# Second scan stage: decay in PSUM, the whole input product and one chunk of the output product on GpSimd, both spread rows copied by ScalarE

### What does this kernel compute?

```python
xc = jax.nn.silu(xc)                                # B x T x 384
params = xc @ w_xproj
B_coef = params[..., :16]
C_coef = params[..., 16:32]
dt = jax.nn.softplus(log_dt @ w_dt + b_dt)
A = -jnp.exp(A_log)                                 # 384 x 16
A_bar = jnp.exp(dt[..., None] * A)
Bu = dt[..., None] * B_coef[:, :, None, :] * xc[..., None]

def step(hst, inp):
    Ab, bu, c = inp
    hst = Ab * hst + bu
    return (hst, jnp.einsum('bds,bs->bd', hst, c))

_, ys = jax.lax.scan(step, h0, (A_bar, Bu, C_coef))  # time first
y = jnp.swapaxes(ys, 0, 1)
y = y + xc * D_skip
y = y * jax.nn.silu(z)
x = residual + y @ w_out
```

### What does the change do?

The scan stage is rearranged. The decay is written by ScalarE to PSUM (two buffers of two banks) and read from there by the scan. The input product of all three chunks, dt xc once a group, and the third chunk of the output product are made by GpSimd; VectorE keeps the scan, the first two chunks of the output product and the gate. ScalarE copies both spread rows (B and C), each from a PSUM bank of its own, and moves the result of a group from PSUM to `dst`. The output products get four buffers instead of two. The skip term xc D becomes three matmuls (five pieces) with a diagonal matrix, ahead of the sum of the products in the same banks; the residual copy is added by an identity matmul behind Wout. The results reuse the banks of the sum. The separate add block is gone: GpSimd adds each group to the running sum.

```diff
-def mamba_scan_block(nc, m, w, load, xc, gate, dt, coef, rates, dst):
...
-    C, OWN = DI // 128, 1
-    s = carve(m.scratch[:], {f"{k}{j}": (128, (C, N), F32) for j in range(2) for k in ("a", "b", "h", "y")}
-              | {f"c{j}": (128, (1, N), F32) for j in range(2)}
-              | {"pick": (96, (32,), BF16), "dtx": (128, (C, N), F32),
+def mamba_scan_block(nc, m, w, load, xc, gate, dt, coef, rates, dst, total):
+    C, W, YS, OWN = DI // 128, DI // 128 * N, 4, 2
+    s = carve(m.scratch[:], {f"{k}{j}": (128, (C, N), F32) for j in range(2) for k in ("b", "h")}
+              | {f"y{j}": (128, (W,), F32) for j in range(YS)}
+              | {f"{k}{j}": (128, (1, N), F32) for j in range(2) for k in ("bc", "cc")}
+              | {"pick": (96, (32,), BF16), "skip": (128, (C, 128), F32), "dtx": (128, (C, N), F32),
                  "gated": (128, (C, N), F32)})
...
+    banks = lambda k: flat(m.psum[:, k:k + 2, :])
+    a = [banks(2 * j)[:, 0:W] for j in range(2)]
+    acc = banks(4)[:, 0:W]
+    by_chunk = lambda t: t.rearrange("p (c t) -> p c t", c=C)
...
@@ -1894,153 +1900,223 @@
...
+            pe.wait_ge(S["skip"], C)
+            def spread_b(g, n):
+                pe.wait_ge(S["copied"], STATES * g + n + 1)
+                nc.tensor.matmul(m.psum[:, 6, 0:N], s["pick"][:, n:n + 1].broadcast_to([96, 128]),
+                                 coef[:, span(g, N)], start=True, stop=True).then_inc(S["spread_b"], 1)
+            def spread_c(g, n):
+                pe.wait_ge(S["y"], STATES * g + n + 2)
+                pe.wait_ge(S["c_copied"], STATES * g + n + 1)
+                nc.tensor.matmul(m.psum[:, 7, 0:N], s["pick"][:, STATES + n:STATES + n + 1].broadcast_to([96, 128]),
+                                 coef[:, span(g, N)], start=True, stop=True).then_inc(S["spread_c"], 1)
+            def skip(g, first):
+                if not first:
+                    pe.wait_ge(S["moved"], 2 * g)
+                for c in range(C):
+                    for at, end in ((0, 512), (512, W)):
+                        lo, hi = max(at, c * N), min(end, c * N + N)
+                        if lo < hi:
+                            nc.tensor.matmul(acc[:, lo:hi], s["skip"][:, c, :],
+                                             xc[:, c, bass.ds(g * N + (lo - c * N), hi - lo)],
+                                             start=lo == at, stop=False)
+            def add(g, q):
+                pe.wait_ge(S["y"], STATES * g + q + 3)
+                pe.wait_ge(S["pool_y"], STATES * g + q + 3)
+                for lo, hi in ((0, 512), (512, W)):
+                    last = nc.tensor.matmul(acc[:, lo:hi], m.identity[:], s[f"y{q % YS}"][:, lo:hi],
+                                            start=False, stop=q == STATES - 1)
+                last.then_inc(S["sum"], 1)
             def out(g, c):
                 if c == 0:
                     pe.wait_ge(S["gated"], g + 1)
...
+                    nc.tensor.matmul(m.psum[0:P, 4 + c, 0:N], w["Wout"][:, k, c * P:c * P + P],
+                                     s["gated"][:, k, :], start=k == 0, stop=False)
+                nc.tensor.matmul(m.psum[0:P, 4 + c, 0:N], m.identity[0:P, 0:P], dst[:, c, span(g, N)],
+                                 start=False, stop=True).then_inc(S["out"], 1)
+            def group(i, first, final):
+                for q in range(STATES):
+                    if q == 1 and not first:
+                        out(i - 1, 0)
+                    spread_c(i, q)
+                    if q + 3 < STATES:
+                        spread_b(i, q + 3)
+                    elif not final:
+                        spread_b(i + 1, q + 3 - STATES)
                     if q == 0 and not first:
-                        pe.wait_ge(S["skip"], C * i)
-                    for c in range(C):
-                        last = nc.tensor.matmul(m.psum[:, 4 + c, 0:N], m.identity[:], s[f"y{q % 2}"][:, c, :],
-                                                start=q == 0, stop=q == STATES - 1)
-                    last.then_inc(S["sum"], 1)
-                spread(0)
-                spread(1)
-                if not first:
-                    out(i - 1, 0)
-                for q in range(STATES):
-                    if q + 2 < STATES:
-                        spread(q + 2)
-                    add(q)
-                    if q == 0 and not first:
+                        add(i - 1, STATES - 1)
+                    if q == 1 and not first:
                         out(i - 1, 1)
-            group(0, True)
-            with pe.Fori(1, GROUPS) as i:
-                group(i, False)
+                    if q == 2:
+                        skip(i, first)
+                        add(i, 0)
+                    if q == 3:
+                        add(i, 1)
+                    if q == 4:
+                        add(i, 2)
+                    if q >= 4:
+                        add(i, q - 1)
+            for n in range(3):
+                spread_b(0, n)
+            group(0, True, False)
+            with pe.Fori(1, GROUPS - 1) as i:
+                group(i, False, False)
+            group(GROUPS - 1, False, True)
+            add(GROUPS - 1, STATES - 1)
...
-            act.sem_inc(S["a"], 2)
+            act.sem_inc(S["copied"], 1)
+            act.sem_inc(S["c_copied"], 1)
             act.wait_ge(S["zero"], 2)
...
+            def move(g, c):
+                act.wait_ge(S["out"], 2 * g + c + 1)
+                own_wait(act, S["act_turn"])
+                nc.scalar.activation(dst[:, c, span(g, N)], m.psum[0:P, 4 + c, 0:N], ACT.Copy).then_inc(S["moved"], 1)
+            def copy_c(g, q):
+                act.wait_ge(S["spread_c"], STATES * g + q + 1)
+                act.wait_ge(S["pool_y"], STATES * g + q + 1)
+                nc.scalar.activation(s[f"cc{q % 2}"][:, 0, :], m.psum[:, 7, 0:N], ACT.Copy).then_inc(S["c_copied"], 1)
+            def group(i, first):
                 for q in range(STATES):
...
+                    at = STATES * i + q
+                    act.wait_ge(S["spread_b"], at + 1)
+                    act.wait_ge(S["b"], at + 1)
+                    nc.scalar.activation(s[f"bc{q % 2}"][:, 0, :], m.psum[:, 6, 0:N], ACT.Copy).then_inc(S["copied"], 1)
+                    if q in (4, 5) and not first:
+                        move(i - 1, q - 4)
+                    act.wait_ge(S["scan"], at + 1)
                     own_wait(act, S["act_turn"])
                     for c in range(C):
-                        last = nc.scalar.activation(bl(s[f"a{q % 2}"][:, c, :])[:, :, 1:L],
+                        last = nc.scalar.activation(bl(a[q % 2][:, c * N:c * N + N])[:, :, 1:L],
...
                                                     ACT.Exp, scale=rates[:, c, q:q + 1])
                     last.then_inc(S["a"], 1)
...
+                    if q >= 2:
+                        copy_c(i, q - 2)
+                    elif not first:
+                        copy_c(i - 1, STATES + q - 2)
+            group(0, True)
+            with act.Fori(1, GROUPS) as i:
+                group(i, False)
+            for q in range(STATES - 2, STATES):
+                copy_c(GROUPS - 1, q)
+            for c in range(2):
+                move(GROUPS - 1, c)
...
         def _(pool):
+            pool.sem_inc(S["b"], 2)
             pool.sem_inc(S["pool_y"], 2)
...
+            def product(g, q, spare):
+                pool.wait_ge(S["c_copied"], STATES * g + q + 2)
+                pool.wait_ge(S["scan"], STATES * g + q + 3)
+                if spare:
+                    pool.wait_ge(S["sum"], STATES * g + q - YS + 1)
+                nc.gpsimd.tensor_tensor(by_chunk(s[f"y{q % YS}"])[:, OWN:C, :], s[f"h{q % 2}"][:, OWN:C, :],
+                                        s[f"cc{q % 2}"].broadcast_to([128, C - OWN, N]), ALU.mult
+                                        ).then_inc(S["pool_y"], 1)
+            def add(g):
+                pool.wait_ge(S["moved"], 2 * g + 2)
+                own_wait(pool, S["pool_turn"])
+                h = total[:, :, span(g, N)]
+                nc.gpsimd.tensor_tensor(h, dst[:, :, span(g, N)], h, ALU.add).then_inc(S["total"], 1)
+            def group(i, first):
+                pool.wait_ge(S["b"], STATES * i + 2)
+                own_wait(pool, S["pool_turn"])
+                nc.gpsimd.tensor_tensor(s["dtx"], dt[:, :, span(i, N)], xc[:, :, span(i, N)],
+                                        ALU.mult).then_inc(S["dtx"], 1)
+                pool.wait_ge(S["dtx"], i + 1)
...
+                    at = STATES * i + q
+                    pool.wait_ge(S["copied"], at + 2)
+                    pool.wait_ge(S["scan"], at + 1)
+                    nc.gpsimd.tensor_tensor(s[f"b{q % 2}"], s["dtx"], s[f"bc{q % 2}"].broadcast_to([128, C, N]),
+                                            ALU.mult).then_inc(S["b"], 1)
+                    if q >= 2:
+                        product(i, q - 2, not first or q - 2 >= YS)
+                    elif not first:
```

(127 more changed lines are left out.)

### What did one profiled run look like?

How to read it: one execution, slowest core, us unless ns; L and a number is a source line. 1 busy time by engine, 2 the same in 40 slices (tenths; PEclk the granted TensorE clock), 3 DMA queues, 4 the chain that set the end, 5 groups by cost and what they waited for, 6 DMA issues and landing times. The chain is left out here.

```text
span 3584.5 us, 42818 instructions
## 1 busy us (share of the span) xinstructions
PE 2559.9 (71%) x11238; PEld 1722.9 (48%) x11238; DVE 1679.7 (47%) x3174; ACT 993.6 (28%) x2108; POOL 651.4 (18%) x731
## 2 busy tenths in 40 slices
PE   7873888898899798698665555518999321678864
PEld 4642666653455476355333333317777221357632
DVE  2456444313899623206599999621111386111143
ACT  1242111134333322324644444312222010112201
POOL 0001000100000010000033333241111457112273
PEclk9776666697899899898799999759999655889986
DMA  4133000111000020000000000005454100024386
GB/s 171 40 124 109 0 0 0 48 44 69 0 0 0 27 80 6 17 0 8 3 1 0 0 0 0 6 29 168 155 168 138 48 21 11 0 89 155 116 65 62
DMA packets 78104, 177.50 MB, mean 50 GB/s; under 512 B 31603, under 2 KB 48706, under 8 KB 74114
## 3 DMA queue, kind: packets, MB, share of 16 engines
q1 hardware_dynamic: 57728, 147.86, 12.2%
q0 software_dynamic: 14720, 21.63, 4.9%
q10 hardware_dynamic: 5600, 7.38, 0.6%
HBM read 125.05 MB, written 51.77 MB: 49 GB/s over the span
## 5 line engine op out<-in xcount | busy, mean ns | idle before, releaser
L2663 DVE TENSOR_TENSOR scratch<-scratch,psum 128x384 f32<-128x384 f32 (+1 forms) x128 | 71.0, 554 | 521.4 <-ACT scratch L2637 521.4
L1972 POOL TENSOR_TENSOR scratch<-scratch 128x576 f32<-128x576 f32 x128 | 180.2, 1408 | 661.1 <-DVE scratch L2024 646.0
L2024 DVE TENSOR_TENSOR_SCAN scratch<-scratch 128x864 f32<-128x864 f32 x128 | 262.2, 2049 | 0.7
L1183 PE MATMUL psum<-scratch,weights 128*96 128x288 f32 x768 | 240.1, 438 | 20.2 <-DVE scratch L1249 20.2
L2588 PE MATMUL psum<-scratch,full 128*128 128x192 f32 (+1 forms) x1024 | 210.4, 351 | 46.2 <-ACT scratch L2628 27.6
L1925 PE MATMUL psum<-scratch,identity 128*128 128x288 f32 x768 | 216.5, 419 | 24.3 <-POOL scratch L1972 24.3
L1955 ACT ACTIVATE scratch<-full,rates 128x280 f32 x384 | 174.8, 518 | 124.3 <-DVE scratch L2024 121.6
L2588 PEld LDWEIGHTS psum<-scratch,full 128*128 128x128 f32 (+1 forms) x1024 | 170.9, 195 | 76.5 <-issue 76.5
L452 PE MATMUL psum<-full,weights 96*116 x384 | 136.5, 519 | 82.7 <-DVEq L480 41.7
L2555 POOL DMA_INDIRECT scratch<-rows,scratch x100 | 91.1, 911 | 554.9 <-DMA scratch<-tokens 517.0
L1925 PEld LDWEIGHTS psum<-scratch,identity 128*128 128x128 f32 x768 | 142.5, 197 | 64.3 <-issue 16.2
(11 more groups left out here) (399 smaller groups left out, 4744.4 us busy)
## 6 DMA issues: line engine op xcount, KB each, us to landing
y<-zeros SPq DMA_DIRECT2D x30, 1152.0 KB, 6.9
full<-a_w SPq DMA_DIRECT2D x28, 1152.0 KB, 4.9
full<-a_w SPq DMA_DIRECT2D x28, 576.0 KB
full<-f_Wgu SPq DMA_DIRECT2D x22, 696.0 KB, 4.2
full<-f_W SPq DMA_DIRECT2D x16, 576.0 KB, 4.1
full<-f_Wdown SPq DMA_DIRECT2D x22, 348.0 KB
y<-scratch ACTq DMA_DIRECT2D x50, 144.0 KB, 3.9
scratch<-patches SPq DMA_DIRECT2D x8, 864.0 KB, 4.4
```

The lines of the kernel that those rows point to most:

```text
L1183: last = nc.tensor.matmul(m.psum[0:P, 6 + c, 0:N], w["Wout"][:, q, c * P:c * P + P], s[f"y{q % 2}"], start=q == 0, stop=q == CH - 1)
L1972: nc.gpsimd.tensor_tensor(s[f"y{q % 2}"][:, OWN:C, :], s[f"h{q % 2}"][:, OWN:C, :], s[f"c{q % 2}"].broadcast_to([128, C - OWN, N]), ALU.mu ...
L2024: nc.vector.tensor_tensor_scan(flat(s[f"h{q % 2}"]), flat(s[f"a{q % 2}"]), flat(s[f"b{q % 2}"]), 0.0, ALU.mult, ALU.add).then_inc(S["scan" ...
```

### How long did it take before?

| | us |
|---|---|
| median of 3 runs | 3601.68 |
| profiled execution, its own time | 3586.24 |
| its span in the trace | 3584.5 |
| VectorE busy in the whole span | 1679.7 |
| GpSimd busy in the whole span | 651.4 |
| ScalarE copy of the C row (L1961, 128x288), mean of 128 | 0.409 |
| VectorE input product (L2015, 128x864), mean of 128 | 1.026 |
| VectorE scan (L2024), mean of 128 | 2.049 |

### Faster or slower?

Change in run time: -2.4%.

| | before | after |
|---|---|---|
| median, us | 3603.8 (3596.44 to 3607.28, 4 runs) | 3513.57 (3510.87 to 3522.78, 4 runs) |
| ratio | | 0.9757, 95 % interval 0.9732 to 0.9781 |
| span of the profiled execution, us | 3584.5 | 3513.3 |
| load of `a_D_skip` to load of `a_w_router`, us | 2292.99 - 1723.00 = 570.0 | 2205.73 - 1723.14 = 482.6 |

What follows compares the result with a forecast made beforehand. GpSimd was to bound the scan stage at 2.9 us a state: eight groups of 52 us make 416, start and drain 18, so 434 against 506, 72 us saved, giving 3530 us, range 3500 to 3580.

Steps and rivals of the forecast that it cites:

- a state got shorter: Scan stage: input product (0.95 us) off VectorE, one output chunk (0.3 us) added; VectorE from 3.30 to 2.65 us a state.
- GpSimd as the new bound: Scan stage: GpSimd bounds at 2.9 us a state; VectorE 2.65, ScalarE 2.4 and TensorE 2.2 us fit below.
- Decay in PSUM keeps GpSimd and VectorE apart: Scan stage: decay in PSUM leaves VectorE one scratch operand per instruction, so no stretch beside GpSimd was expected.
- a stretch, 3.2 ns an element: Old add block: with two SBUF operands VectorE's add stretched to 7.43 us, 3.2 ns an element against 1.2.
- worst case of 3.9 us a state: Scan stage: GpSimd slowed by a scan beside it; eight groups about 540 us, kernel 3650 us; slower had chance 0.08.
- the state, 2.9 us: GpSimd per state: 2.0 us for the whole input product, 0.8 for one chunk, with a semaphore's gap 2.9 us.
- 434 forecast: Whole new scan stage: eight groups make 416 us, start and drain 18, so 434 against 506, 72 us saved.
- Start and drain: Scan stage outside its eight groups: 18 us, added to their 416 us.
- A group, 52 us: One of eight groups: 16 x 2.9, plus 2.0 for dtx, 1.4 for GpSimd's residual add, about 2 of waiting.
- about 2 us of waits: Per group: skip matmuls wait until both moves of the group before are done, about 2 us.
- 506 us: Old scan stage with its add block, which ends at 2293; the stage alone takes 497 us.
- The feared slowdown of GpSimd by a scan beside it: Scan stage: strongest way to slower, a scan beside GpSimd nearly always; 3.9 us a state, kernel 3650 us; slower 0.08.

### Why was the prediction right?

It said 3530 us (3500 to 3580), faster; the kernel takes 3513.57 us. The direction and the bound were right, and the gain was 90 us instead of 72.

- **Main cause: a state got shorter, as forecast.** Within a group VectorE had no gap, at 3.30 us a state. The change moved the input product of all three chunks from VectorE to GpSimd, which then needs 2.00 + 0.75 us from start to start, and a state takes 2.755 us: over the 127 steps from the first scan to the last this is 69 of the 87.4 us that the stage got shorter. With the product put back on VectorE (and the output product split as before), everything else kept, the stage takes 51.3 us more, and the ratio to the kernel before is 0.9884 instead of 0.9757. Its states cost 76 us more and the rest of the stage 25 us less: dtx and the residual add then run on a GpSimd that has idle time (this reason is read from the trace, not tried). So 51.3 us is what moving the products brings, net.
- **GpSimd as the new bound: right.** The prediction had GpSimd at 2.9 us a state and VectorE at 2.65 below it. With GpSimd making two output chunks instead of one, a state took 3.37 us and the stage 64.2 us more, although VectorE had less to do. With one of VectorE's two chunks left out the stage moved by 0.4 us. VectorE is close behind, though: with GpSimd's output product cut to 32 columns a state fell only to 2.69 us, VectorE's own pace. GpSimd is the bound by 0.065 us, so the split between the two engines leaves almost nothing to gain in the steady state.
- **Decay in PSUM keeps GpSimd and VectorE apart: right, but read too mildly.** The add block before had VectorE at 7.43 us beside GpSimd at 5.03, which was read as a stretch, 3.2 ns an element. It was a wait: both began at 2285.3, VectorE ended 2.42 us after GpSimd, and that is about what its 2304 elements take alone (an estimate: 0.45 us for 288 and 1.06 for 864 elements make 1.06 ns an element, 2.4 us for 2304). With the decay put back in SBUF, VectorE's scan stood still until GpSimd's product had ended, GpSimd's next product stood still until the scan had ended, a state took 4.41 us and the kernel was 3.2 % slower than the one before. So the place of one scan operand decides between a gain of 2.4 % and a loss of 3.2 %: in this kernel moving the product pays only together with it. The forecast rightly expected no stretch with the decay in PSUM; what it read as one costs more than its worst case of 3.9 us a state. The Trainium skill, page "SBUF — State Buffer", section "SBUF: two separate sides", states this as an exclusive lock on a port pair: a VectorE instruction with two SBUF inputs and a GpSimd instruction that reads SBUF hold each other up for whole instructions, whichever started first. The trace agrees, in both orders (in the run with the decay in SBUF: scan held for 1.86 us, product for about 1.6 us).
- **Mis-sized: the state, 2.9 us.** The forecast added 2.0 us for the input product, 0.8 for one chunk and 0.1 for a semaphore's gap. The state measured 2.755 us. The durations themselves came out as estimated from a 128x576 product and a 96x2304 add (2.05 and 0.81 us against 2.0 and 0.8), but their records overlap by 0.05 us from start to start and there is no semaphore gap between them when what they wait for is already there. 128 x 0.145 = 18.6 us, which is more than the whole error of the stage (434 forecast, 418 measured, 1786.9 to 2204.9). Start and drain took about 14 us instead of the 18 forecast, and what a group costs beyond its states was put about 7 us too low over the eight, so part of the error cancelled.
- **A group, 52 us: measured 50.5** for the second (dtx at 1835.43, the next at 1885.98) and 50.5 to 51.9 for the five behind it. Of it 44.1 are the 16 states, 2.2 dtx with its wait, 1.4 the residual add and 2.8 waits. The forecast had about 2 us of waits, because the skip matmuls come behind the moves of the group before. That wait is there but costs 1.1 us; the larger one, 1.7 us, was not foreseen: at the second state the spread of the C row queues on TensorE behind the matmuls with Wout, and ScalarE's copy and GpSimd's product wait for it. That is read from the timeline below and was not tried by a run of its own.
- **The changes of group and the end of the stage: in the sum, but not named.** The forecast set the whole new stage against 506 us and named only what a change of group costs after (52 - 46.4). It read VectorE as never resting before; within a group that is so, but at a change VectorE stood waiting for TensorE, 1.21, 2.14 and 0.89 us in the lines below. From the first scan to the last, the seven changes took 8.9 us each beyond the states before and take 7.0 after, 13 us less; from the last scan to the end of the stage (the load of `a_w_router`) it was 22.2 us, 8.3 of them the add block, and is 14.3; the first scan comes 3.3 us later. With the 69 us of the states that makes the 87.4. With the products undone and all this kept, 36.1 us remained as gain. Which of the parts (skip as matmuls, four output buffers, the moves on ScalarE, no add block) brings how much of it was not tried.
- **The feared slowdown of GpSimd by a scan beside it** (3650 us) did not come with the decay in PSUM: its products took 2.05 and 0.81 us on the mean of 128.

A change of group in the kernel before, from the timeline of VectorE (the bracket is idle time and what ended it):

```profile
1844.49 1.05 DVE L2015 TENSOR_TENSOR scratch<-scratch,psum 128x864 f32<-128x864 f32 x1 [1.21 <-PE psum L1914]
...
1853.52 0.45 DVE L2001 TENSOR_TENSOR full<-psum,full 96x288 f32 x1 [2.14 <-PE psum L1904]
...
1858.04 0.45 DVE L2001 TENSOR_TENSOR full<-psum,full 96x288 f32 x1 [0.89 <-PE psum L1904]
```

The second state of a group in the changed kernel:

```profile
1846.71 1.70 PE L1942 MATMUL psum<-scratch,weights 128*96 128x288 f32 x6 [1.28 <-DVE scratch L2086]
...
1848.73 0.29 PE L1915 MATMUL psum<-coef,scratch 96*128 x1
...
1849.05 0.41 ACT L1994 ACTIVATE scratch<-psum 128x288 f32<-128x288 f32 x1 [2.34 <-PE psum L1915]
...
1849.62 0.80 POOL L2035 TENSOR_TENSOR scratch<-scratch 128x288 f32<-128x288 f32 x1 [1.70 <-ACT scratch L1994]
```

TensorE begins the Wout matmuls when the gate is done, spreads the C row only after them, the copy starts at 1849.05 and GpSimd's product 1.70 us late.

### What carries over to other kernels?

When work is moved from a full VectorE to an idle GpSimd, look first at which operands the remaining VectorE instructions read: with two in SBUF the two engines took turns here, with one in PSUM they ran side by side. Moving the products brought 51 us of the stage; leaving the decay in SBUF would have cost 192. Size the move by both engines' start-to-start times; where they end level, as here at 2.755 and 2.69 us, the next gain is at the ends of the groups and not in the split. Count what leaves the full engine once per group as well as once per state.

### What did the runs show of the hardware?

- The scan with the decay in PSUM took 1.957 us (mean of 128), with it in scratch 2.049; from start to start 1.87 against 1.99. In the kernel before the scan began at 2001.70 while GpSimd's product ran until 2001.96, and ended 1.81 us after that: the 0.12 us were waiting as well, since in the run with the decay in SBUF it also ended 1.81 us after GpSimd's product, and the first scan of the kernel before, with GpSimd not yet at work, took 1.96 us with its decay in scratch (the line below). PSUM as such made the scan no faster.

```profile
1789.40 1.96 DVE L2024 TENSOR_TENSOR_SCAN scratch<-scratch 128x864 f32<-128x864 f32 x1
```

- GpSimd's products of two SBUF operands took 0.256 us for 32 columns, 0.80 for 288, 1.41 for 576 and 2.05 for 864, so 2.1 to 2.2 ns for each further element, and its add of 2304 elements 5.03 us, 2.2 ns an element in all. The Trainium skill, "GPSIMD Engine Reference", section "Elementwise — side-by-side cycle accounting", has 4497 ns for an add of 2048 elements, 2.2 ns an element as well: the trace agrees.
- ScalarE's exponentials of 280 columns took 0.486 us into PSUM and 0.518 into SBUF (means of 384); with the decay put back in SBUF it was 0.519 again.
